# Int8 attentions with another order of the row normalisation, a seventh phase in the masked one, and projections with three-strip remainders

### What does this kernel compute?

```python
def quant_act(x):
    s = jnp.max(jnp.abs(x), axis=-1, keepdims=True) / 127.0 + 1e-08
    q = jnp.clip(_ste_round(x / s), -127.0, 127.0)
    return (q, s, jnp.sum(q, axis=-1, keepdims=True))

# first layer
h = layer_norm(x, ln1_g, ln1_b, 1e-06)
q8, s, sm = quant_act(h)
q = quant_linear(q8, s, sm, wq1, bq1).reshape(b, n, H, D)      # k, v alike
a = attn(q, k, v)                                             # softmax(q k^T / sqrt(D)) v
a8, sa, sma = quant_act(a)
x = x + quant_linear(a8, sa, sma, wo1, bo1)
h = layer_norm(x, ln2_g, ln2_b, 1e-05)
q8, s, sm = quant_act(h)
q = quant_linear(q8, s, sm, wq2, bq2).reshape(b, n, H, D)
a = attn(q, k, v, mask[:, None, :, :])                        # k, v from cond
a8, sa, sma = quant_act(a)
x = x + quant_linear(a8, sa, sma, wo2, bo2)
...
# last layer, each of its two attentions: ctx is the normed x, then the context
q = (x @ Wq).reshape(bsz, sq, H, HD).transpose(0, 2, 1, 3)
k = (ctx @ Wk).reshape(bsz, sk, H, HD).transpose(0, 2, 1, 3)
v = (ctx @ Wv).reshape(bsz, sk, H, HD).transpose(0, 2, 1, 3)
q = _fake_quant(q, NBITS)
```

### What was edited?

In both int8 attentions DVE takes the statistics of tile `i+4` at the start of a pass, ahead of the quantisation of tile `i+3`, and centres its rows before the residual of the output instead of after it; POOL computes the inverse deviation early, and scales and shifts before it adds the output's bias. In the masked attention the output of a tile moves one pass later (a seventh phase), with two buffers for the exponentials: the value products of tile `i-1` stand between projection and scores, the mask is added in two halves, and three of four mask products stand before the maximum's transposition, one behind it. In both attentions the output projection now stands behind that transposition. In `project` the last 32 input features of q, k and v lie on three row strips (partitions 0, 32, 64) of one weight tile, q, k and v have one PSUM bank each, and their remainders are multiplied one after the other from three strips; the copies of the transposed rows fill three strips for that in the first projection, and the host fills them in the second.

```diff
--- before.py
+++ after.py
@@ -162,16 +162,16 @@
...
-        def sweep6(eng, body):
+        def sweep7(eng, body):
             def flags(i):
-                return [0 <= i + d < B for d in (4, 3, 2, 1, 0, -1)]
+                return [0 <= i + d < B for d in (4, 3, 2, 1, 0, -1, -2)]
             for i in range(-4, 4):
...
                 for u in (4, 5):
-                    body(r * 2 + u, u % 2, True, True, True, True, True, True)
-            for i in range(B - 4, B + 1):
+                    body(r * 2 + u, u % 2, True, True, True, True, True, True, True)
+            for i in range(B - 4, B + 2):
                 body(i, i % 2, *flags(i))
@@ -1069,7 +1069,7 @@
...
         q_cols, k_cols, k8_in, v8_in = count("q_cols"), count("k_cols"), count("k8_in", 64), count("v8_in", 16)
-        added = count("added")
+        added = count("added", 2)
...
@@ -1243,7 +1243,7 @@
...
                 kT = sb(st, "kT", [128, 2, 4, 128])
-                P = sb(st, "P", [128, 16, 128])
+                P = sb(st, "P", [128, 2, 16, 128])
                 oT = sb(st, "oT", [128, 4, 128])
...
...
@@ -1316,16 +1316,33 @@
...
-                            w, j, f = 1 - u, i - 1, i + 2
-                            if S and not own:
-                                g.wait_ge(*mask_in.after(i + 1))
-                                hold(g)
-                                g.tensor_scalar(mask[:, w], mask[:, w], ROOT, None, ALU.mult).then_inc(mask_up.up(), 1)
-                            if N:
-                                round_pool(g, i + 3, w, a, C, n_int, n_hi, n_cor)
-                            if T_:
-                                round_pool(g, j, w, b, C, t_int, t_hi, t_cor)
...
+                            w, f = 1 - u, i + 2
+                            j, jw, O_ = (i - 1, w, T_) if own else (i - 2, u, U_)
+
+                            def rstd_of():
+                                if N4:
+                                    norm_pool_a(g, i + 4, u, s, eps)
+
+                            def rows_of():
+                                if N:
+                                    round_pool(g, i + 3, w, a, C, n_int, n_hi, n_cor)
+
+                            def output_of():
+                                if O_:
+                                    round_pool(g, j, jw, b, C, t_int, t_hi, t_cor)
+                            if own:
+                                rstd_of()
+                                rows_of()
+                                output_of()
+                            else:
+                                if S:
+                                    g.wait_ge(*mask_in.after(i + 1))
+                                    hold(g)
+                                    g.tensor_scalar(mask[:, w], mask[:, w], ROOT, None, ALU.mult).then_inc(mask_up.up(), 1)
+                                output_of()
+                                rstd_of()
+                                rows_of()
                             if F:
...
@@ -1334,20 +1351,18 @@
...
                                                     ALU.add).then_inc(headed.up(), 1)
-                            if N4:
-                                norm_pool_a(g, i + 4, u, s, eps)
                             if F and own:
...
                                                 ALU.add).then_inc(headed.up(), 1)
-                            if T_:
+                            if N4:
+                                norm_pool_b(g, i + 4, u, s)
+                            if O_:
                                 g.wait_ge(*y_res.after(j))
                                 g.tensor_tensor(xb(j), y[:], bo[:], ALU.add).then_inc(x_new.up(), 1)
-                            if N4:
-                                norm_pool_b(g, i + 4, u, s)
...
@@ -1356,11 +1371,19 @@
...
-                            k, w, j, f = i + 1, 1 - u, i - 1, i + 2
-                            if N:
-                                round_vector(v, i + 3, w, s.row[:, w, :], a, normed, n_amax, n_s, n_rs, n_round, n_int)
-                            if T_:
...
+                            k, w, f = i + 1, 1 - u, i + 2
+                            j, jw, O_ = (i - 1, w, T_) if own else (i - 2, u, U_)
+
+                            def rows_of():
+                                if N4:
+                                    norm_vector_a(v, i + 4, u, s)
+                                if N:
+                                    round_vector(v, i + 3, w, s.row[:, w, :], a, normed, n_amax, n_s, n_rs, n_round, n_int)
+
+                            if own:
+                                rows_of()
+                            if O_:
                                 heads_o = ps[:, 6, :].rearrange("p (h d) -> p h d", d=HP)
...
@@ -1369,7 +1392,9 @@
...
                                                 ALU.mult).then_inc(o_done.up(), 1)
-                                round_vector(v, j, w, o[:], b, o_done, t_amax, t_s, t_rs, t_round, t_int)
+                                round_vector(v, j, jw, o[:], b, o_done, t_amax, t_s, t_rs, t_round, t_int)
+                            if not own:
+                                rows_of()
                             if F:
...
@@ -1383,34 +1408,40 @@
...
                                     v.wait_ge(*mask_up.after(k))
-                                    v.tensor_tensor(ms[:], ps[:, 0:4, :].rearrange("p b (c k) -> p (b c) k", c=4),
-                                                    mask[:, w, 0:1, :].broadcast_to((128, 16, 128)), ALU.add).then_inc(added.up(), 1)
+                                    for n in range(2):
+                                        v.tensor_tensor(ms[:, 8 * n:8 * n + 8], ps[:, 2 * n:2 * n + 2, :].rearrange("p b (c k) -> p (b c) k", c=4),
+                                                        mask[:, w, 0:1, :].broadcast_to((128, 8, 128)), ALU.add).then_inc(added.up(), 1)
                                     v.wait_ge(*added.after(k))
...
                             if N4:
-                                norm_vector_a(v, i + 4, u, s)
-                            if T_:
+                                norm_vector_b(v, i + 4, u, s)
+                            if O_:
                                 v.wait_ge(*out_proj.after(j))
...
                                 v.wait_ge(*y_sw.after(j))
-                                v.scalar_tensor_tensor(out=y[:], in0=y[:], scalar=b.s[:, w:w + 1], in1=xb(j),
+                                v.scalar_tensor_tensor(out=y[:], in0=y[:], scalar=b.s[:, jw:jw + 1], in1=xb(j),
                                                        op0=ALU.mult, op1=ALU.add).then_inc(y_res.up(), 1)
-                            if N4:
-                                norm_vector_b(v, i + 4, u, s)
...
-                            k, w, j = i + 1, 1 - u, i - 1
...
+                            k, w = i + 1, 1 - u
+                            j, jw, O_ = (i - 1, w, T_) if own else (i - 2, u, U_)
+
+                            def output_up(m):
+                                act.wait_ge(*valued.after(m))
+                                if later(m, 1):
+                                    act.wait_ge(*o_turned.after(m - 1))
+                                act.copy(oT[:].rearrange("p c q -> p (c q)"), ps[:, 6, :]).then_inc(o_up.up(), 1)
                             if S:
...
@@ -1418,39 +1449,40 @@
...
                                     if later(k, 2):
-                                        act.wait_ge(*scores_t_all.after(j))
+                                        act.wait_ge(*scores_t_all.after(i - 1))
                                     act.copy(kT[:, w].rearrange("p c q -> p (c q)"), ps[:, 5, :]).then_inc(k_cols.up(), 1)
...
                                 act.wait_ge(*scores_t_all.after(i))
-                                if later(i, 1):
-                                    act.wait_ge(*valued.after(j))
-                                act.activation(P[:].rearrange("p b q -> p (b q)"), ps[:, 0:4, :].rearrange("p b q -> p (b q)"),
+                                if later(i, 2):
+                                    act.wait_ge(*valued.after(i - 2))
+                                act.activation(P[:, u].rearrange("p b q -> p (b q)"), ps[:, 0:4, :].rearrange("p b q -> p (b q)"),
                                                ACT.Exp, scale=1.0 / ROOT).then_inc(exped.up(), 1)
-                            if N:
+                            if N and own:
                                 round_scalar(act, i + 3, w, a, C, n_round, n_int, act_turned)
-                            if T_:
-                                round_scalar(act, j, w, b, C, t_round, t_int, oa_turned)
+                            if O_:
+                                round_scalar(act, j, jw, b, C, t_round, t_int, oa_turned)
+                            if T_ and not own:
+                                output_up(i - 1)
+                            if N and not own:
```

(131 more changed lines are left out.)

### What does the profiler show before the change?

The page is one execution under the profiler, slowest core; times in us unless marked ns, Lnnn a source line. Parts: engine busy times, 40 slices in busy tenths (PEclk is TensorE's granted clock), DMA queues, the critical chain, the costliest instruction groups (busy, mean ns, idle before and its releaser), DMA issues. The chain is left out here.

```text
span 8247.6 us, 174508 instructions
## 1 busy us (share of the span) xinstructions
PE 6470.4 (78%) x58488; PEld 4015.2 (49%) x58488; DVE 4192.3 (51%) x7952; ACT 3546.1 (43%) x8906; POOL 2274.6 (28%) x3324
## 2 busy tenths in 40 slices
PE   3688878888788799999999994227797226779999
PEld 2455545555333466777777542114453113445445
DVE  4166656666688412433343355767644776711111
ACT  0155544444455213444444325986423996611111
POOL 0055544444355200000000144541134551111110
PEclk9778778888655699999999996559998558989999
DMA  4400001111000252111111122322232332200000
GB/s 136 133 1 0 0 9 40 37 39 37 21 0 0 80 193 88 37 36 40 37 37 36 50 82 95 111 93 71 68 109 104 109 113 62 66 28 9 11 9 12
DMA packets 353752, 461.48 MB, mean 56 GB/s; under 512 B 119680, under 2 KB 229312, under 8 KB 353376
## 3 DMA queue, kind: packets, MB, share of 16 engines
q1 hardware_dynamic: 353632, 459.90, 17.9%
HBM read 264.71 MB, written 195.05 MB: 56 GB/s over the span
## 5 line engine op out<-in xcount | busy, mean ns | idle before, releaser
L1998 ACT ACTIVATE junk<-ps,bias,const 128x128 bf16<-128x128 f32 x2048 | 959.4, 1367 | 6.2 <-DVE bias L1952 6.2
L1998 ACT ACTIVATION_READ_ACCUMULATOR junk<-ps,bias,const 128x1 f32 x2048 | 939.4, 1114 | 0.0
L2027 PE MATMUL ps<-kT,qT 32*128 32x128 bf16 x2048 | 155.5, 302 | 675.5 <-ACT qT L2011 440.0
L1934 POOL TENSOR_SCALAR nat<-nat,const 128x288 f32<-128x288 f32 x384 | 545.9, 1431 | 407.1 <-DMA nat<-qkv_dram 391.2
L2262 PE MATMUL ps<-actT,wu 128*128 128x512 f32 x1152 | 515.8, 599 | 3.4 <-ACT actT L2244 3.4
L2027 PEld LDWEIGHTS ps<-kT,qT 32*128 32x128 bf16 x2048 | 88.3, 126 | 742.7 <-ACT junk L1998 702.2
L1847 PE MATMUL ps<-wqkv,actT 128*128 128x432 f32 (+3 forms) x1152 | 446.8, 512 | 0.0
L1949 DVE TENSOR_REDUCE negm<-ps 128x8 f32<-128x1024 f32 x256 | 313.4, 1224 | 255.0 <-PE ps L2027 254.9
L2235 ACT ACTIVATE gel<-ps,bu 128x512 f32<-128x512 f32 x144 | 91.9, 684 | 808.1 <-PE ps L2269 808.1
L2548 POOL COPY row<-x 128x288 f32 (+1 forms) x128 | 54.6, 427 | 1295.5 <-PE ps L2660 1295.2
L2601 ACT ACTIVATE P<-ps 128x2048 f32<-128x2048 f32 x128 | 240.3, 1877 | 352.3 <-PE ps L2644 352.3
(11 more groups left out here) (280 smaller groups left out, 16090.3 us busy)
## 6 DMA issues: line engine op xcount, KB each, us to landing
qkv_dram<-nat SPq DMA_DIRECT2D x128, 432.0 KB, 2.4
nat<-qkv_dram SPq DMA_DIRECT2D x128, 432.0 KB, 3.3
v_dram<-vs SPq DMA_DIRECT2D x96, 512.0 KB, 3.0
q_dram<-hd SPq DMA_DIRECT2D x128, 384.0 KB, 2.4
hd<-q_dram SPq DMA_DIRECT2D x128, 256.0 KB, 2.6
kt_dram<-ks SPq DMA_DIRECT2D x96, 256.0 KB, 2.2
hv<-v_dram SPq DMA_DIRECT2D x128, 136.0 KB
hd<-v_dram SPq DMA_DIRECT2D x64, 256.0 KB, 2.7
```

The source lines that it names most:

```text
L1934: last = g.tensor_scalar(r, r, const[:, 3 + m:4 + m], const[:, 8 + m:9 + m], ALU.mult, ALU.max)
L1998: last = act.activation(junk[:, n, :], ps[:, 2 * h + b_, 128 * c:128 * c + 128], ACT.Exp, bias=bias[:, u, n:n + 1], scale=const[:, 6:7], a ...
L2027: last = pe.matmul(ps[:, j, 128 * c:128 * c + 128], qT[r, u, c, :], kT[r, u, c, :], start=True, stop=True, skip_group_check=True)
```

### How fast was the old version?

| what | value |
|---|---|
| time, median of 3 runs (lowest to highest) | 8245.11 us (8240.69 to 8246.87) |
| the profiled execution's own time | 8249.38 us |
| its span, first to last instruction | 8247.6 us |
| mean granted TensorE clock, share of full speed | 0.835 |
| PE busy | 6470.4 us (78%) |
| PEld busy | 4015.2 us (49%) |
| DVE busy | 4192.3 us (51%) |
| ACT busy | 3546.1 us (43%) |
| POOL busy | 2274.6 us (28%) |

### What was expected?

VectorE's waits for POOL were taken to bound the unmasked attention, the order around the maximum the masked one, TensorE the projections; 110 + 85 + 100 = 295 us saved gives 7950 us, range 7840 to 8080.

### Faster or slower?

Change in run time: -3.1%.

| what | before | after |
|---|---|---|
| time, median (lowest to highest) | 8245.11 us (8240.69 to 8246.87) | 7987.25 us (7986.38 to 7990.66) |
| ratio after to before, 95% interval | | 0.9689 [0.9667, 0.9711] |
| span of the profiled execution | 8247.6 us | 7984.6 us |
| unmasked attention, first to last maximum | 758.3 us | 651.0 us |
| masked attention, first to last maximum | 891.6 us | 851.6 us |

A forecast was written before the change was run, and what follows sets the result against it.

The forecast's parts named there:

- the first of three terms: Unmasked int8 attention: an earlier normalisation fills VectorE's 2.36 us wait for POOL, 1.7 us a tile, 110 us over 64.
- the second term: Masked attention: earlier first masks, later projection, deferred value products and output shorten the loop about 1.3 us, 85 us over 64.
- the third: Both projections: 32-row remainders side by side save 0.8 us a tile, 50 us in each projection, 100 in both.
- Two stops: Unmasked attention: TensorE's 10 us a tile and the scores-maximum-exponential loop keep the gain short of 2.36 us.
- The failed step: Masked attention: first masks after half the addition and projection behind the transposition, among other moves, shorten the loop about 1.3 us.
- The strongest counter-case of the forecast: Masked attention: TensorE's clock stays low, three masks take 5.7 us, loop grows over 2 us, 8300 us; slower given 0.09.
- the 1.2 us that had been priced: Projections: three remainders shrink from 1.68 us to about 0.5 us a tile; 0.8 of these 1.2 us was counted.
- What stopped the overlap's gain: Projections: VectorE's scans and copies come close, so only 0.8 of 1.2 us a tile was counted.

### Why was the prediction right, and where its terms were off?

The kernel took 7987 us; 7950 us, in a range of 7840 to 8080, had been forecast. The direction was right, and the mechanism of the first of three terms; the second term was sized at twice what it gave, and the third came out right in part by luck.

**Unmasked attention: forecast 110 us, measured 107 us (758.3 to 651.0 us).** The step was that VectorE's in-order queue loses 2.36 us a tile waiting for POOL to scale and shift rows, that an earlier start of the normalisation lets other work fill this wait, and that 1.7 us of it can be had. This is shown: with the old normalisation order put back alone, the stage took 815.3 us and the kernel 8144 us, and VectorE waited 2.4 us a tile for POOL again. With the new order and the output projection in its old place the stage took 643.8 us. So the gain of this stage is the normalisation order's. Two stops had been named, TensorE's 10 us of work a tile and the loop through scores, maximum and exponential. The tile did end at 10.3 us, but TensorE's work was not the stop: at a granted clock of 0.96 it was busy 337 of 400 us, about 8.7 us a tile, and with the projection in its old place a tile took 10.2 us at 0.85. The loop was not tested by a run.

**Masked attention: forecast 85 us, measured 40 us (891.6 to 851.6 us).** The failed step was that the order of instructions alone would shorten the loop by 1.3 us a tile, with the first masks starting after half of the mask's addition; it shortened by 0.6 us. Three masks fit beside the rest of the addition and the maximum at full clock, in 2.84 us. But TensorE stood still for 1.1 us in each tile, waiting for quantised rows, and behind that gap its granted clock was 0.50: three masks took 4.26 us and held up the maximum's transposition by 1.5 us. The kernel before had a clock of 0.50 at its masks too. The strongest counter-case of the forecast had named a low clock, masks of 5.7 us and a slower kernel; the low clock came, but it took only half of the gain. With six extra transpositions, whose result is not read, in the gap the clock stayed at 1.00, a tile took 12.2 us, 2.0 us less than before the change, and the kernel 7889 us. VectorE's wait of 3.2 us for the output projection was the rival cause, and it fell: with the projection moved ahead of the transposition the kernel took 7979 us, for part of the wait then moved to the scores, and a tile still took 13.6 us at a clock of 0.88; only in the stage's first tiles, where the clock was 1.00, did it take 12.0 us. Which of this attention's moves (deferred output, halved addition, order of the masks, the normalisation order, which took away VectorE's wait of 2.4 us for POOL here too) gave the 40 us was not tried.

**Projections: forecast 100 us, measured 108 us (346.3 to 304.0 us and 371.3 to 305.9 us).** The sum was right, its make-up only partly: that it met the forecast is luck, since an unpriced gain of 48 us filled in for 40 us that the overlap fell short of. The three 32-row remainders did shrink by overlapping, from 1.72 to 0.76 us a tile, 0.96 of the 1.2 us that had been priced. But 0.8 us a tile had been counted for that, and the overlap carried 60 us over 128 tiles, 0.47 us each. The other 48 us, which the forecast had not priced, came with the remainders standing together: TensorE goes from products of 128 rows to products of 32 rows and back once a tile instead of twice (first projection) or three times (second), and each time costs about 0.4 us beyond the columns. That is read from the starts of the matmuls, 5.44, 5.03 and 4.66 us for the same columns with three, two and one such change; no run moved the grouping alone. What stopped the overlap's gain was named as VectorE's scans and copies, and that is near the mark: the scans are not too long in themselves, but they stood ahead of the centring, and TensorE, busy 290 of 290 us before, waited 41 of 290 us for rows, up to 1.4 us at a time. With the centring ahead of the scans a tile took 4.2 instead of 4.8 us and the kernel 7902 us.

The Trainium skill, "TensorEngine Tiling (Array Packing)", section "Tiling Modes", states that row tiles of 32 rows work independently and can run products in parallel. The runs agree: three remainders from three strips took 0.76 us, from one strip 1.72 us.

**The main cause of the measured outcome**, then, is two things of like size: the normalisation order in the unmasked attention (107 us of the stage) and the projections' regrouping (108 us, of which 60 by the overlap of remainders; without that overlap the kernel is at 8044 us). With the old normalisation order alone put back the kernel is at 8144 us, more than 107 us higher, since the output projection's new place costs 57 us with that order. The masked attention adds 40 us.

### What carries over to other kernels?

In an in-order queue look for the step whose producer sits on another engine, and put work that is ready between request and use; here a wait of 2.4 us a tile went by a mere change of order, and the tile became 1.7 us shorter. When a loop is shortened, look for the next wait in the same rows, since here two of three kinds of stage were then held back by another one: a clock drop, worth 83 us, and scans ahead of a centring, worth 73 us. Price a TensorE stage at both clock levels whenever the new order leaves a gap in it. Put products of the same number of rows next to each other: here each change between 128 and 32 rows and back cost about 0.4 us.

### What did the runs show of the hardware that was not expected?

In the masked attention a gap of 1.1 us in which TensorE did nothing was followed by stretches of 1 us at 0.73, 0.50 and 0.56 of its clock, although TensorE was busy for 93% to 100% of them; six 128x128 transpositions (0.82 us) in the gap kept the clock at 1.00 and saved 83 us of the stage. In the projections matmuls of 128 rows followed each other at about 0.84 ns a column for spans of 144, 288 and 432 columns, but each change to products of 32 rows and back cost about 0.4 us on top. A higher mean clock is no sign of a faster stage by itself: with two places of the output projection the unmasked attention took 10.3 us a tile at 0.96 and 10.2 us at 0.85.
